# Attention on one core: the value and sum batches of a half grouped into two bursts, the sums turned by transposes

**Profile.** How to read it: one execution, slowest core, us unless ns; L and a number is a source line. 1 busy time by engine, 2 the same in 40 slices (tenths; PEclk the granted TensorE clock), 3 DMA queues, 4 the chain that set the end, 5 groups by cost and what they waited for, 6 DMA issues and landing times. The chain is left out here.

```text
span 2119.1 us, 28903 instructions
## 1 busy us (share of the span) xinstructions
PE 1908.0 (90%) x10693; PEld 1352.2 (64%) x10693; DVE 1033.0 (49%) x1961; ACT 639.2 (30%) x1263; POOL 768.8 (36%) x686
## 2 busy tenths in 40 slices
PE   6788884799999999996995899999969999999997
PEld 3466663455555555544663688888858888888885
DVE  8378774556555565643896655545511211111111
ACT  4222221355555555552443312221101111111110
POOL 0244454666665666520000322222113223223222
PEclk9899897699999999998997899999979999999999
DMA  8344446333333333314885411121169999999995
GB/s 322 114 162 160 154 153 175 89 83 80 86 85 85 85 90 85 90 39 148 282 279 202 130 60 60 60 97 62 40 226 327 324 324 331 326 322 331 317 329 159
DMA packets 161047, 364.12 MB, mean 172 GB/s; under 512 B 21972, under 2 KB 58966, under 8 KB 148568
## 3 DMA queue, kind: packets, MB, share of 16 engines
q1 hardware_dynamic: 138424, 304.90, 44.1%
q0 software_dynamic: 20992, 49.30, 10.2%
q10 hardware_dynamic: 1536, 8.66, 1.0%
HBM read 256.77 MB, written 103.72 MB: 170 GB/s over the span
## 5 line engine op out<-in xcount | busy, mean ns | idle before, releaser
L1800 PEld LDWEIGHTS r_p<-r_xt,r_w 128*128 128x128 f32 (+1 forms) x3072 | 351.5, 183 | 31.9 <-issue 29.9
L751 DVE TENSOR_REDUCE c_mx<-c_unit 128x2 f32<-128x832 f32 x256 | 255.8, 1021 | 222.8 <-PE c_unit L918 222.3
L1800 PE MATMUL r_p<-r_xt,r_w 128*128 128x128 f32 (+1 forms) x3072 | 353.9, 275 | 1.4 <-ACT r_xt L1770 0.7
L838 ACT ACTIVATE c_e<-c_ps 128x512 f32<-128x512 f32 x416 | 248.0, 598 | 239.1 <-PE c_ps L932 214.4
L1692 POOL DMA_INDIRECT out<-r_y,r_added_to x64 | 101.6, 1587 | 353.6 <-remote 315.5
L710 POOL TENSOR_TENSOR c_es<-c_e 128x512 f32<-128x512 f32 x128 | 164.8, 1299 | 176.8 <-ACT c_e L838 176.5
L703 POOL DMA_INDIRECT c_rows<-kv_scratch,c_rowidx x208 | 201.0, 966 | 60.0 <-issue 55.0
L1731 DVE TENSOR_TENSOR r_h<-r_silu,r_p 128x256 f32<-128x256 f32 x64 | 27.0, 421 | 330.2 <-ACT r_silu L1767 330.2
L932 PE MATMUL c_ps<-c_q,c_kt 104*128 104x512 f32 x384 | 180.6, 474 | 0.7 <-ACT c_e L838 0.7
L1809 PE MATMUL r_py<-r_w,r_h 128*128 128x512 f32 (+1 forms) x384 | 175.4, 593 | 0.0
L932 PEld LDWEIGHTS c_ps<-c_q,c_kt 104*128 104x128 f32 x384 | 72.0, 189 | 160.0 <-issue 80.4
(11 more groups left out here) (212 smaller groups left out, 3438.3 us busy)
## 6 DMA issues: line engine op xcount, KB each, us to landing
r_w<-w SPq DMA_DIRECT2D x64, 1408.0 KB, 6.9
r_w<-w SPq DMA_DIRECT2D x64, 512.0 KB, 7.4
kv_scratch<-b_kvrow SPq DMA_DIRECT2D x32, 512.0 KB, 3.2
c_q<-qh_scratch SPq DMA_DIRECT2D x64, 256.0 KB, 5.7
r_w<-w SPq DMA_DIRECT2D x64, 192.0 KB, 9.4
a_x<-x SPq DMA_DIRECT2D x8, 1024.0 KB, 10.1
xnt_scratch<-a_xt ACTq DMA_DIRECT2D x8, 1024.0 KB, 6.8
b_x<-xnt_scratch SPq DMA_DIRECT2D x8, 1024.0 KB, 6.3
```

The lines of the kernel that those rows point to most:

```text
L751: nc.vector.tensor_reduce(mx[:, h, 2 * m:2 * m + 2, j], unit_of("scores", g, h, p)[:, :, 0:SLOTS], AX_X, ALU.max).then_inc(s1_read, 1)
L838: nc.scalar.activation(e[:, tt % 2, n], ps[at % 2][:], ACT.Exp, scale=SCALE).then_inc(exp_done, 1)
L1800: last = nc.tensor.matmul(bank[0:size, c * P:(c + 1) * P], w13[:, s, k, start + at:start + at + size], xt[:, b, k * P:(k + 1) * P], start= ...
```

**Starting point.**

| | before |
|---|---|
| median of 3 runs | 2122.73 us (2121.41 to 2123.19) |
| profiled execution, its own time | 2120.9 us |
| its span | 2119.1 us |
| attention stage, from the first sums to the last normalise | about 423 to 972 us |
| stretch 700 to 860 us: TensorE busy | 157.54 of 160 us, granted clock 1.00 |
| the same stretch: VectorE, ScalarE, GpSimd busy | 93.97, 90.38, 100.73 us |
| half that begins at 707.85 us, next half | starts 16.9 us apart (707.85, 724.73) |

**Task.**

```python
mask = ...   # per sequence and head: the topk = 409 keys with the highest routing value
scores = jnp.einsum('bhqd,bhkd->bhqk', q, k) / math.sqrt(HEAD_DIM)      # HEAD_DIM = 32
sparse = jnp.where(mask[:, :, None, :], scores, -jnp.inf)
probs = jax.nn.softmax(sparse.astype(jnp.float32), axis=-1).astype(q.dtype)
out = jnp.einsum('bhqk,bhkd->bhqd', probs, v)
```

**Modification.** The batches `weigh(tt - 1, 2)`, `weigh_last`, `sum_third` and `sum_rest` (two batches) of the half before stand together in slot 4, and `weigh(tt, 0)` and `weigh(tt, 1)` in slot 10. Before, they stood in slots 12, 1, 3, 4, 5 and 9. `copy_out` moves to slot 5 in both kinds of half. The sums are turned by full transposes of 128 columns instead of products with every 32nd column of the identity, and the reciprocal reads every 32nd column of the result.

```diff
@@ invert
                 dve.wait_ge(sums_turned, tt + 1)
-                nc.vector.reciprocal(inv[:], psm[:, 0:4 * MQ]).then_inc(inverted, 1)
+                nc.vector.reciprocal(inv[:], psm[:, 0:HALF:DH]).then_inc(inverted, 1)
                 dve.wait_ge(inverted, tt + 1)
@@ ScalarE's list
-                    if n == (4 if h == 0 else 2) and tt >= 1:
+                    if n == 5 and tt >= 1:
                         copy_out(tt - 1)
@@ turn_sums
                 for c in range(MQ):
-                    last = nc.tensor.matmul(psm[:, 4 * c:4 * c + 4], sums[:, c * P:(c + 1) * P], ident[:, 0:P:DH], start=True, stop=True)
+                    last = nc.tensor.transpose(psm[:, c * P:(c + 1) * P], sums[:, c * P:(c + 1) * P], ident[:])
                 last.then_inc(sums_turned, 1)
@@ TensorE's list
-                    if n == 1 and tt >= 1:
+                    if n == 4 and tt >= 1:
+                        weigh(tt - 1, 2)
                         weigh_last(tt - 1)
-                    if n == 3 and tt >= 1:
                         sum_third(tt - 1)
-                    if n == 4 and tt >= 1:
                         sum_rest(tt - 1)
                     if n == 7 and tt >= 1:
                         turn_sums(tt - 1)
                     if n == 10 and tt >= 1:
                         spread_inverses(tt - 1)
-                    if live and n in (5, 9, 12):
-                        weigh(tt, (n - 5) // 4 if n < 12 else 2)
+                    if live and n == 10:
+                        weigh(tt, 0)
+                        weigh(tt, 1)
```

**Predicted.** TensorE was taken to bound attention, with 48 us removed from it; VectorE's exposed chain would make two halves 35.8 against 33.9 us, x 15 = 28 us longer: 2151 us, 8 in 10 between 2116 and 2184.

**Outcome.** The kernel now needs 2.1% more time.

| | before | changed |
|---|---|---|
| median, 4 runs each | 2122.07 us (2120.63 to 2123.19) | 2167.33 us (2161.30 to 2169.30) |
| profiled execution's span | 2119.1 us | 2164.8 us |
| ratio | | 1.021, 95% interval 1.0191 to 1.0228 |

The changed kernel is slower by 2.1%, 45 us. Up to the first move of v between the halves (at 420.3 us before, at 424.2 us now) and from the last normalise on, the two spans differ by +3.9 and -1.9 us; the other 43.7 of the 45.7 us between them arise in attention. From the first to the last normalise of the output it takes 578.7 us instead of 537.8.

The account below looks back on a forecast made before the run.

Parts of the forecast that it names:

- TensorE set the pace: In attention, 423 to 972 us: TensorE busy 157.5 of 160 us at full clock, the other engines under two thirds.
- 0.5 us a half: Turning the sums by transposes: 4 weight loads instead of 8, 0.5 us a half off TensorE.
- 0.25 us for each switch: Batches of 32-column products on TensorE: each switch to or from other work costs about 0.25 us.
- 1.0 us a half saved: Grouping on TensorE: six bursts become two, 4 x 0.25 = 1.0 us a half.
- some 0.15 us for entering: Part of the switch cost on TensorE: some 0.15 us more on entering a batch of 32-column products.
- 35.8 us for two halves against 33.9: Two halves in attention: 35.8 us with the change against 33.9 before, x 15 pairs = 28 us longer.
- 16.9 us: Length of a half in attention before the change, taken for all 32 halves.
- 19.8 forecast: From the slot 4 burst through VectorE's chain, the turning of the maxima and the next burst: about 19.8 us.
- the 16.0: The other half, with ScalarE's exps and two copies after one another in slot 5: about 16.0 us.
- The path: VectorE's pairs, negate, move of v and next half's first pair delay turning the maxima: 12.3 us plus some 2.5.
- The way to the other side: Hand-overs overlap almost wholly: halves of 18.1 + 15.0 us, 12 us won, 2111 us; chance of faster 0.14.
- the likeliest case: Whole kernel: 2151 us predicted, with a chance of 0.78 that it is slower.

**Why the prediction was right.**

**The main cause.** The loss of 45 us comes from taking the batches out from between TensorE's other work. They had covered the time that VectorE needs for its reduces, its negate and its move of v. With the bursts, TensorE reaches the turning of the maxima in the h = 1 half (four transposes, into a buffer that a reduce must have read first) earlier and waits 1.83 us there for the reduce, in each two halves. With this turning moved from slot 3 to slot 5, behind the burst, and with it ScalarE's copy of the turned maxima from slot 4 to slot 6, the time fell from 2167.3 to 2130.0 us; with only VectorE's move of v put behind the second reduce, to 2138.7 us. Neither takes away work.

**TensorE was the limit before.** The forecast had TensorE set the pace. Right in the main: with only the sums turned by transposes, the kernel took 2108.2 us against 2120.1, 12 us less, where the forecast gave 0.5 us a half, 16 us, to this part. Two halves went from 35.6 to 34.7 us.

**What a switch costs.** The forecast was 0.25 us for each switch between batches of 32-column products and other work, and 1.0 us a half saved. A batch takes 0.86 us inside a burst, and alone 1.00 us, as in the kernel before:

```profile
702.68 1.07 PE L951 MATMUL c_pout<-c_e,c_v 128*32 128x512 f32 x8
...
703.68 0.50 PE L932 MATMUL c_ps<-c_q,c_kt 104*128 104x512 f32 x1
```

So leaving costs 0.14 us. The rest, put at some 0.15 us for entering, is shown by no run. Nor did any run turn the saving into time: with the transposes and only the batches of slots 5 and 9 brought together in slot 10, the kernel took 2122.9 us, 15 us more than with the transposes alone. VectorE then held TensorE up by 0.59 and 0.52 us in every h = 0 half, where with the transposes alone it is a single 0.45 us. That is some 0.66 of the 1.0 us that two halves are longer; the rest is not accounted for. The page "TensorEngine Tiling (Array Packing)" of the Trainium skill says in its section "Key Properties" that changing the tiling mode "drains the TensorE". This trace agrees: the weight load of the score product waits 0.84 us behind a batch of 32-column products, in a single batch and behind a burst of five alike.

**How the added waits were sized.** The forecast was 35.8 us for two halves against 33.9, so 1.9 us more; measured were 37.4 against 35.6, 1.8 us more. The difference was right and both sums were 1.6 to 1.7 us too low, so that the two errors cancelled, which is luck. The base was misread: 16.9 us is the length of one half of the two, the one with h = 1, and was taken for both, while the h = 0 half takes 18.7 us. The new h = 0 half and its burst were sized too short by the same amount or so: from the burst in slot 4 of the h = 0 half to the end of that in the h = 1 half it is 37.4 - 16.8 = 20.6 us, against 19.8 forecast, and the other is 16.8 against 16.0. The terms given for the first, 12.3 us of VectorE's work, 2.5 us of hand-overs, 0.7 us and a burst of 4.5 us, add up to 20.0, not 19.8; the 16.0 was given without terms. The path was right: it ends at the turning of the maxima in the h = 1 half, where the largest of the added waits was found. The way to the other side, hand-overs that overlap almost wholly and halves of 18.1 and 15.0 us, did not come: they are 20.6 and 16.8.

**What was left out.** The measured time is 16 us over the likeliest case. Two things that were not in the sum came to some 19 us; against them, the longer halves themselves made 25 us, 14 times 1.8, where the forecast had 28.

The first is the clock, some 13 us. In the changed kernel it fell to 1.2 GHz five times between 426 and 594 us of the trace. Each time the fall came while TensorE waited to turn the maxima in the h = 1 half, the first time at 426.1 us. This is the timeline of the changed kernel:

```profile
426.98 1.07 PE L905 MATMUL c_unit<-c_ident,c_ma 128*104 128x128 f32 x4 [2.41 <-DVE c_mx L751]
427.70 0.78 PE L932 MATMUL c_ps<-c_q,c_kt 104*128 104x512 f32 x1
428.40 1.94 PE L951 MATMUL c_pout<-c_e,c_v 128*32 128x512 f32 x8
...
434.07 1.03 PE L971 MATMUL c_psm<-c_e,c_ones_last 128*32 128x512 f32 x8
```

A batch takes 1.94 us there instead of 1.06. Two halves with a drop of 6.8 us took 40.2 to 41.5 us instead of 37.4. The five stretches with a drop, from 424.2 us on, took together 15.7 us more than five times 37.4. In the kernel before, the same five, which have the extra work of the early halves but no drop, took 2.2 us more than five times 35.6. With the turning of the maxima behind the burst, or the move of v later, no drop occurred until the last halves, and both kernels gained some 15 us more than their shorter halves explain (37 against 14 x 1.5, 29 against 14 x 1.0).

The second is the end of the stage, 6 us. In the last halves there are no score pairs for the maxima of a next group, and VectorE has next to nothing to do. The intervals between the last four normalises were 13.9, 13.4 and 9.1 us before and are 15.5, 15.9 and 11.1 us now. The timeline of the changed kernel shows ScalarE idle through the burst of five, and TensorE then waiting for it:

```profile
987.89 0.60 ACT L838 ACTIVATE c_e<-c_ps 128x512 f32<-128x512 f32 x1 [4.26 <-PE c_ps L932]
...
989.50 0.66 PE L977 MATMUL c_psm<-c_ident,c_sums 128*128 128x128 f32 x4 [0.46 <-ACT c_sums L851]
...
991.72 0.50 PE L932 MATMUL c_ps<-c_q,c_kt 104*128 104x512 f32 x1 [0.72 <-ACT c_e L838]
```

So the other explanation, that a long burst starves ScalarE, seems true where ScalarE is the next limit. That reading of the last halves rests on the trace; no run isolates it. Part of the 6 us is the clock again: it was at 1.2 GHz for 3.4 us from 1006.4 us on, which by the half speed costs at most 1.7 us, an estimate; the kernel before kept the full clock there until its last normalise.

**How much ScalarE had in the rest.** The smaller part. With its copy of the output moved away from its copy of the sums, to slot 8, the kernel took 2158.6 us, 9 us less. At full clock two halves took 36.8 us instead of 37.4, and TensorE still waited 37.9 us in all at the turning of the maxima.

**What stays open.** Against the transposes alone the bursts cost 59 us. Putting the turning of the maxima behind the burst gives back 37. The other 22 us lie in the two halves that take 35.9 instead of 34.7 us (14 x 1.2 = 17 us; with the burst in slot 10 alone they take 35.7) and in the last halves (42.7 instead of 35.8 us for the last three intervals). Within two halves TensorE stands 2.2 us with the turning behind the burst and 0.5 us with the transposes alone, and the trace puts 1.8 and 0.45 us of that to VectorE's reduces. No run takes both away. Whether bursts gain anything at all where nothing is hidden behind single batches is not shown: with the burst of slot 4 only in the h = 0 half, that of slot 10 only in the h = 1 half and all other batches single, the kernel took 2124.0 us, 16 over the transposes alone, with 13.5 us of a new wait for the output bank that the arrangement made.

**What to carry to other kernels.**

Work of the limiting engine that stands between products for another engine is also that engine's time to keep up. Before grouping it, take the longest chain of the other engine between two points where the limiting engine needs it, and compare it with what the limiting engine has left in between: here there was no slack at the turning of the maxima, which followed the end of the reduce by 0.14 us before the change as it does after it, and 2 us of batches were taken out ahead of it. A TensorE that is busy 157.5 of 160 us does not show this; the time from the end of the reduce to the start of the turning does. If grouping is wanted, let the group stand ahead of the point where the other engine's result is needed, as with the turning moved behind the burst, and measure the length of a whole period of the schedule, not of one of its unequal halves.

**What the runs showed of the hardware.**

In the changed kernel the granted clock fell to 1.2 GHz for 6.8 us at a time and every 41 us, from 426 to 556 us of the trace, once more for 3.4 us at 590, and then not again up to the last halves, although TensorE's busy share was the same: 30.2 of 34 us in the stretch that ends in a drop at 508 us, and 38.6 of 43 us from 597 us on, at a clock of 1.00 to the end of the pairs. With a drop of 6.8 us the two halves took 2.8 to 4.1 us more than without, part of which is the other work of the early halves.

All five falls came while TensorE waited at the turning of the maxima in the h = 1 half. In the four long ones this wait was 2.4, 2.4, 3.0 and 2.4 us, as VectorE there also worked on the output weights or bias next to the move of v; in the fifth it was 1.1 us. From 629 us on it was 1.8 us and no fall came. With VectorE's move of v later, it was 1.1 to 1.9 us in the early halves, and none came either. But the length of the wait is not the whole account: with ScalarE's copy of the output in slot 8, waits of 1.8 us went with a drop of 3.4 us in every second stretch from 620 to 923 us. And in the kernel before the one drop, at 666 us, came where TensorE had last waited 0.45 us, at 663. Why the drops of the changed kernel stopped at about 590 us, the runs do not show.
